# One unrolled token-block program in place of four staged loops after attention

## The edit

The four phases become one unrolled program over units (group of feature tiles, token block, feature tile). Down products of 3 to 5 feature tiles (7 Taylor terms) accumulate in PSUM before X is added once; down products of the coded SwiGLU follow the gate and up products three units later, half of them after each of the two. The low part of the hidden values (`low`) moves from VectorE to GpSimd. GpSimd no longer scales or splits coded weights; VectorE does. The norm of a token block is made while the neighbouring stage runs, and experts of the first three blocks run between units of the last SwiGLU, which now has one bank for gate and one for up. The routing takes its two weights from the difference of the top two logits. Of the two functions `leave` the first is ScalarE's, the second VectorE's; `left` is TensorE's wait for a bank to be empty.

```diff
-class BlockNorm:
...
+GROUPS0 = ((0, 1, 2, 3, 4), (5, 6, 7, 8), (9, 10, 11, 12, 13))
+GROUPS1 = ((0, 1, 2), (3, 4, 5), (6, 7, 8, 9))
+UNITS0 = [(h, b, i) for h, tiles in enumerate(GROUPS0) for b in range(4) for i in tiles]
+UNITS1 = [(h, b, i) for h, tiles in enumerate(GROUPS1) for b in range(4) for i in tiles]
+N0, N1 = len(UNITS0), len(UNITS1)
+QT0, QF1 = N0, N0 + 4 * (G + 1)
...
+NORM_AT = {first + t: (L, t) for L, first in ((1, 0), (2, 5), (3, 10), (4, 46), (5, 51)) for t in range(4)}
+STATS_AT = {(2, 0): 2, (2, 1): 3, (3, 0): 7, (3, 1): 8, (4, 0): 44, (4, 1): 45, (5, 0): 49, (5, 1): 50,
+            (6, 0): 54, (6, 1): 55}
+FUSE_AT = {45: 0, 52: 1, 53: 2, 55: 3}
...
+def bank_order(m):
+    if m >= 2 and m % 2 == 0 and m // 2 - 1 in NORM_AT:
+        return (1, 2, 3, 0)
+    return (0, 1, 2, 3)
+class TokenPhase:
...
+        def total(m):
+            pool.wait_ge(self.s_tv, 2 * m + 2)
+            t = self.T[:, m % 4]
+            nc.gpsimd.tensor_tensor(t[:, 0, :], t[:, 0, :], t[:, 1, :], ALU.add).then_inc(self.s_sum, 1)
+        def low(n):
+            pool.wait_ge(self.s_hh, n + 1)
+            nc.gpsimd.tensor_tensor(self.HL[:, n % 3, :], self.T[:, (2 * n + 1) % 4, 0, :],
+                                    self.HH[:, n % 3, :].bitcast(F32), ALU.subtract).then_inc(self.s_hlp, 1)
...
+        for n in range(N0):
+            if n >= 1:
+                total(2 * n - 1)
+            for L in (2, 3, 4, 5):
+                if STATS_AT[L, 1] == n - 1:
+                    power(L)
+            if n >= 2:
+                low(n - 2)
+            total(2 * n)
+        total(2 * N0 - 1)
+        low(N0 - 2)
+        low(N0 - 1)
...
+        def leave(n, g):
+            m = 2 * n + g
+            for p, k in enumerate(bank_order(m)[0:2]):
+                act.wait_ge(self.s_gu, 4 * m + p + 1)
+                if n >= 2:
+                    if g == 0:
+                        act.wait_ge(self.s_h, n - 1)
+                    else:
+                        act.wait_ge(self.s_hlp, n - 1)
+                c = UNITS0[n][2] * 8 + g * 4 + k
+                nc.scalar.activation(self.T[:, m % 4, p, :], PB[k][:, :], ACT.Identity, scale=self.sgu[:, c:c + 1]
+                                     ).then_inc(self.s_ta, 1)
+        def split(q, src, ready, count):
+            act.wait_ge(ready, count)
+            if q >= 3:
+                act.wait_ge(self.s_dn, q - 2)
+            nc.scalar.copy(self.HH[:, q % 3, :], src).then_inc(self.s_hh, 1)
...
+        for n in range(N0):
+            leave(n, 0)
+            if n in NORM_AT:
+                norm(*NORM_AT[n])
+            for i in range(F0 // P):
+                if FIRST0[i] - 1 == n:
+                    codes(i)
+                if FIRST0[i] + 1 == n:
+                    down_high(i)
...
+            leave(n, 1)
+            act.wait_ge(self.s_sum, 2 * n + 1)
+            nc.scalar.activation(self.T[:, 2 * n % 4, 0, :], self.T[:, 2 * n % 4, 0, :], ACT.Silu
+                                 ).then_inc(self.s_silu, 1)
+            if n in NORM_AT:
+                high(*NORM_AT[n], 0)
+            if n >= 1:
+                split(n - 1, self.T[:, (2 * n - 1) % 4, 0, :], self.s_h, n)
...
+        def leave(n, g):
+            m = 2 * n + g
+            for p, k in enumerate(bank_order(m)[2:4]):
+                dve.wait_ge(self.s_gu, 4 * m + p + 3)
+                dve.wait_ge(self.s_ta, 2 * m + p + 1)
+                c = UNITS0[n][2] * 8 + g * 4 + k
+                t = self.T[:, m % 4, p, :]
+                nc.vector.scalar_tensor_tensor(t, PB[k][:, :], self.sgu[:, c:c + 1], t, ALU.mult, ALU.add
+                                               ).then_inc(self.s_tv, 1)
+        def times_up(n):
+            dve.wait_ge(self.s_silu, n + 1)
+            dve.wait_ge(self.s_sum, 2 * n + 2)
+            t = self.T[:, (2 * n + 1) % 4, 0, :]
+            nc.vector.tensor_tensor(t, t, self.T[:, 2 * n % 4, 0, :], ALU.mult).then_inc(self.s_h, 1)
+        def add(q, js):
+            v, b = VISIT[q][0:2]
+            for j in js:
+                if j < 3:
+                    dve.wait_ge(self.s_acc, 3 * v + j + 1)
+                else:
+                    dve.wait_ge(self.s_dn, q + 1)
+                x = X[:, 4 * b + j, :]
+                nc.vector.tensor_tensor(x, x, PB[4 + j][:, :], ALU.add).then_inc(self.s_xa, 1)
...
+        for n in range(N0):
+            if n >= 4 and VISIT[n - 4][3]:
+                add(n - 4, (2, 3))
+            leave(n, 0)
+            if n >= 1:
+                times_up(n - 1)
+            leave(n, 1)
+            if n in NORM_AT:
+                low(*NORM_AT[n], 0)
+            if n >= 3 and VISIT[n - 3][3]:
+                add(n - 3, (0, 1))
...
-def coded_swiglu_phase(nc, X, PB, ident, XTH, XTL, gu_in, d_in, gu_scale, d_scale):
...
+        def left(m, k):
+            p = bank_order(m).index(k)
+            if p < 2:
+                pe.wait_ge(self.s_ta, 2 * m + p + 1)
+            else:
+                pe.wait_ge(self.s_tv, 2 * m + p - 1)
+        def down(q, js=range(4)):
+            v, b, first, last = VISIT[q]
+            if q < QT0:
+                i = UNITS0[q][2]
+                hi, lo = self.DH[i % 6], self.DL[i % 6]
+                if js[0] == 0:
+                    if FIRST0[i] == q:
+                        pe.wait_ge(self.s_dl, i + 1)
+                    pe.wait_ge(self.s_hlp, q + 1)
+            elif q < QF1:
+                m = (q - QT0) % (G + 1)
+                hi, lo = self.FH[m], self.FL[m]
+                if b == 0:
+                    pe.wait_ge(self.s_fl, m + 1)
+                pe.wait_ge(self.s_hlv, q - QT0 + 1)
+            else:
+                i = UNITS1[q - QF1][2]
+                hi, lo = self.EH[i % 4], self.EL[i % 4]
+                if FIRST1[i] == q - QF1:
+                    pe.wait_ge(self.s_el, i + 1)
+                pe.wait_ge(self.s_hlv, q - QT0 + 1)
+            for j in js:
+                if first and v > 0:
+                    pe.wait_ge(self.s_xa, 4 * (v - 1) + j + 1)
+                c = slice(j * P, (j + 1) * P)
+                ins = three_pass(nc, PB[4 + j][:, :], (self.HH[:, q % 3, c], self.HL[:, q % 3, c]),
+                                 (hi[:, :], lo[:, :]), first, last)
+                if j == 3:
+                    ins.then_inc(self.s_dn, 1)
+                elif last:
+                    ins.then_inc(self.s_acc, 1)
...
+        for n in range(N0):
+            h, b, i = UNITS0[n]
+            for g in range(2):
+                m = 2 * n + g
+                if g == 0 and FIRST0[i] == n:
+                    pe.wait_ge(self.s_q, i + 1)
+                if g == 0 and h == 0 and i == 0:
+                    pe.wait_ge(self.s_xlo, 4 * b + 4)
+                for k in bank_order(m):
+                    if g == 0 and k == 0 and n >= 1 and n - 1 in NORM_AT:
+                        L, t = NORM_AT[n - 1]
+                        pe.wait_ge(self.s_xlo, 4 * L + t + 1)
+                    elif m >= 1:
+                        left(m - 1, k)
+                    nc.tensor.matmul(PB[k][:, :], self.Q[i % 6][:, g, k, :], self.XTH[:, b, k, :],
+                                     start=True, stop=False)
+                    nc.tensor.matmul(PB[k][:, :], self.Q[i % 6][:, g, k, :], self.XTL[:, b, k, :],
+                                     start=False, stop=True).then_inc(self.s_gu, 1)
+                if g == 1 and n in NORM_AT:
+                    left(m, 0)
+                    turn(*NORM_AT[n], 0)
+                if n >= 3:
+                    down(n - 3, (0, 1) if g == 0 else (2, 3))
+        down(N0 - 3)
+        up(0)
+        down(N0 - 2)
+        gate(0)
+        down(N0 - 1)
+        for b in range(4):
+            for m in range(G + 1):
+                down(QT0 + 7 * b + m)
+                if b < 3 and m == 2:
+                    up(b + 1)
+                if b < 3 and m == 4:
+                    gate(b + 1)
...
+        for u in range(1, N1):
+            for a in range(2):
+                swiglu(u, a)
...
+            down(QF1 + u - 1)
...
+        weighed(2, range(4), 3, 2)
+        down(QF1 + N1 - 1)
+        pe.wait_ge(self.s_htl, 3)
+        output(2, 0, 3)
+        output(2, 1, 2)
+        pe.wait_ge(self.s_silu, N0 + N1)
+        output(2, 2, 0)
+        pe.wait_ge(self.s_h, N0 + N1)
+        output(2, 3, 1)
+        for t in range(4):
+            pe.wait_ge(self.s_xa, 4 * 27 + t + 1)
+            turn(11, t, 4 + t)
+        pe.wait_ge(self.s_y, 12)
+        for t in range(4):
+            hidden(3, t, 2 + t // 2)
+        for pair in range(2):
+            pe.wait_ge(self.s_xhi, 4 * 11 + 4)
+            weighed(3, (2 * pair, 2 * pair + 1), 4 + pair, 4 + pair)
+        for pair in range(2):
+            pe.wait_ge(self.s_htl, 4 + pair)
+            for t in (2 * pair, 2 * pair + 1):
+                output(3, t, (6, 7, 0, 1)[t])
...
-def swiglu_phase(nc, X, PB, XTH, XTL, gu_in, d_in):
...
```

(321 more changed lines are left out.)

1118 lines of the change are left out of this document (433 added, 685 removed).

## The computation

```python
x = x + _L0_attn_ref(_layernorm(x, axis=-1), ...)   # 32 heads of 16, rotary, causal
x = x + _L0_ffn_ref(_layernorm(x, axis=-1), ...)    # int4 codes x group scales, SwiGLU, 1792 features
x = x + _L1_attn_ref(_layernorm(x, axis=-1), ...)   # Taylor terms m=0..6 plus a SwiGLU of 1248 features
x = x + _L1_ffn_ref(_layernorm(x, axis=-1), ...)    # 8 rank-16 experts, top 2 by softmax
return x
```

## The kernel as it stood

| | us |
|---|---|
| median of 3 runs | 1502.56 (1496.83 to 1503.87) |
| span of the profiled execution | 1502.1 |
| TensorE busy | 1374.9 (92%) |
| VectorE / ScalarE / GpSimd busy | 987.1 / 751.8 / 324.5 |
| ScalarE eviction of a coded group (L802) | mean 0.690 |
| VectorE eviction of a coded group (L863) | mean 0.745 |
| one 512-column add into X (L903) | mean 0.686 |

### Profiler output for the unedited kernel

How to read it: one execution, slowest core, us unless ns; L and a number is a source line. 1 busy time by engine, 2 the same in 40 slices (tenths; PEclk the granted TensorE clock), 3 DMA queues, 4 the chain that set the end, 5 groups by cost and what they waited for, 6 DMA issues and landing times. The chain is left out here.

```text
span 1502.1 us, 23416 instructions
## 1 busy us (share of the span) xinstructions
PE 1374.9 (92%) x8176; PEld 1115.6 (74%) x8176; DVE 987.1 (66%) x1743; ACT 751.8 (50%) x1524; POOL 324.5 (22%) x215
## 2 busy tenths in 40 slices
PE   4999999999999768999999999789979999999976
PEld 4888888888888546776776776567768888888864
DVE  6888888888787667778778778667413332333346
ACT  4767677677777557547547457353122212221152
POOL 4010010100110026447447357100010111101010
PEclk9999999999999879999999999899989999999988
DMA  3200000000000021101101000110020000100003
GB/s 147 84 1 2 0 0 0 0 0 0 0 0 1 1 86 43 43 15 56 42 14 56 31 11 0 32 32 1 0 84 14 28 28 15 41 0 1 1 15 112
DMA packets 12881, 38.95 MB, mean 26 GB/s; under 512 B 1952, under 2 KB 2336, under 8 KB 12320
## 3 DMA queue, kind: packets, MB, share of 16 engines
q1 hardware_dynamic: 12832, 38.30, 7.4%
HBM read 34.10 MB, written 4.19 MB: 25 GB/s over the span
## 5 line engine op out<-in xcount | busy, mean ns | idle before, releaser
L773 POOL TENSOR_TENSOR cU<-cU,cW 128x512 f32<-128x512 f32 x112 | 182.5, 1629 | 179.7 <-DVE cW L863 179.7
L929 PE MATMUL PB<-XTH,Q 128*128 128x512 f32 x448 | 189.2, 422 | 28.7 <-DVE cU L863 16.3
L802 ACT ACTIVATE cT<-PB,cturn_act 128x512 f32<-128x512 f32 x224 | 142.2, 690 | 102.1 <-PE PB L931 101.8
L330 ACT ACTIVATE PR<-PB,nmx 128x128 f32<-128x128 f32 (+1 forms) x512 | 174.3, 430 | 36.2 <-DVE nmx L421 33.9
L931 PE MATMUL PB<-XTL,Q 128*128 128x512 f32 x448 | 178.5, 398 | 0.0
L929 PEld LDWEIGHTS PB<-XTH,Q 128*128 128x128 f32 x448 | 85.3, 190 | 83.5 <-DVE cU L863 21.8
L1045 DVE TENSOR_TENSOR HFb<-PB,SGb 128x512 f32<-128x512 f32 x40 | 27.7, 692 | 174.6 <-ACT SGb L1024 174.6
L421 DVE TENSOR_REDUCE nmx<-PB 128x2 f32<-128x512 f32 (+1 forms) x192 | 128.5, 684 | 18.0 <-PE PB L524 10.0
L63 PE MATMUL PB<-XTH,GUHb 128*128 128x512 f32 x320 | 125.6, 393 | 8.2 <-POOL GULb L1003 8.2
L268 POOL TENSOR_TENSOR RA<-RA,RB 128x512 f32<-128x512 f32 x32 | 45.0, 1406 | 391.8 <-DVE RB L396 391.8
L64 PE MATMUL PB<-XTL,GUHb 128*128 128x512 f32 x320 | 125.4, 392 | 0.0
(11 more groups left out here) (202 smaller groups left out, 3295.0 us busy)
## 6 DMA issues: line engine op xcount, KB each, us to landing
craw<-in_gu SPq DMA_DIRECT2D x14, 512.0 KB, 3.2
rawb<-in_gu SPq DMA_DIRECT2D x10, 512.0 KB, 3.5
X<-in_x SPq DMA_DIRECT2D x8, 512.0 KB, 3.2
out<-eY SPq DMA_DIRECT2D x8, 512.0 KB, 2.8
craw<-in_d SPq DMA_DIRECT2D x7, 512.0 KB, 3.3
cscl<-in_sd SPq DMA_DIRECT2D x7, 512.0 KB, 4.1
X<-in_wqkvo SPq DMA_DIRECT2D x3, 1024.0 KB, 6.6
rawb<-in_d SPq DMA_DIRECT2D x5, 512.0 KB, 3.5
```

Of the source, the lines that this page charges most:

```text
L330: ins = nc.scalar.activation(PR[:, j, h * w:(h + 1) * w], SC[j][:, h * w:(h + 1) * w], ACT.Exp, bias=nmx[:, j, h:h + 1])
L773: nc.gpsimd.tensor_tensor(U[:, s % 2, g, :], U[:, s % 2, g, :], W[:, g, :], ALU.add).then_inc(s_sum, 1)
L802: nc.scalar.activation(T[:, g, k, :], PB[k][:, :], ACT.Identity, scale=scale(turn_act, s, g, k)).then_inc(s_t, 1)
L929: nc.tensor.matmul(PB[k][:, :], Q[:, slot, g, k, :], XTH[:, k, tok], start=True, stop=False)
```

## Measured

Change in run time: -4.3%.

The kernel after takes 1436.8 us (median of 4 runs, 1435.56 to 1437.74) against 1502.78 before: 66.0 us less, a ratio of 0.9569 (95% interval 0.9554 to 0.9584). The time forecast was 1412 us.

What follows compares the result with a forecast made beforehand. TensorE was taken to bind: 546 us of attention, 788 for 3488 matmuls, about 35 for transposes and small products less 8, 10 for first units, 30 for the last chain, 11 of stalls: 1412 us, 1390 to 1450 8 times in 10.

Steps and rivals of the forecast that it cites:

- seams and experts would be filled: Seams at 955 to 990 and 1080 to 1116 us take the neighbour stage's work; three quarters of experts under last SwiGLU.
- the last block's chain of norm, routing, output and store: At the kernel's end: the last block's chain stays alone, about 30 us.
- TensorE would bind there with little slack: Coded stage: a unit costs TensorE 28 matmuls, 6.3 us, against about 4.1 on ScalarE, 5 on VectorE, 4.9 on GpSimd.
- the danger named: Coded stage: shared memory access stretches a unit from 6.3 to 8.2 us, losing 106 us; kernel ends at about 1518 us.
- VectorE's product: Coded stage, per unit: one product on VectorE of 1.08 us, beside four evictions of 0.745.
- 10 us for the first units: First units, which have no down products to fill in: about 10 us added.
- 11 for stalls: About 11 us of stalls added to the sum, not placed at any one stretch.
- the 48 additions in place of 112: Coded stage: VectorE's additions cut from 112 to 48, leaving it about 5 us a unit against TensorE's 6.3.

## Review

### Why the prediction was right in kind and 25 us too low

The main cause of the gain is that work which ran alone at the seams now lies under products of TensorE. 66.0 us went (1502.8 to 1436.8). TensorE's waits at the two seams, before the Taylor stage and before the second SwiGLU, fell from 27.0 to 2.0 us, and the stretch behind the last SwiGLU down product from 68.9 to 26.8. Two runs put a part of it back: with the expert blocks all behind the last SwiGLU the kernel took 1456.6 us (19.8 of the gain), and with the first two Taylor norms behind the coded stage 1456.8 (20.0, of which a wait of 10.3 us belongs to that run's own order of work). The shorter routing alone isn't seen: with the expert blocks last, the end took 70.0 us with it and 68.9 in the kernel before. A third part is seen in the traces only: the 8.2 us in which TensorE waited for GpSimd's split of the first SwiGLU weights, with a granted clock of 0.68 there, are gone, since that split now falls into the Taylor stage. The forecast said that seams and experts would be filled; that holds.

The end. The forecast kept about 30 us for the last block's chain of norm, routing, output and store. It took 26.8 us. Right.

The coded stage. The forecast was that TensorE would bind there with little slack, 6.3 us for a unit (one feature tile with one block of 512 tokens). That holds for a steady unit, 6.35 us, and the danger named, a loop through GpSimd that stretches a unit to 8.2 (a figure given without a row), didn't come: GpSimd was busy 59.1 of 88 us in the steady stretch. VectorE's product was cheaper than taken, 0.70 us, not 1.08.

What failed is the step that allowed 10 us for the first units and 11 for stalls. The coded stage alone lost 40 against the pace of TensorE, 19 more than allowed, which is most of the 25 us; the rest is spread over small terms and wasn't traced. So the stage shrank by only 10 us from before (415.9 to 411.2, of which 5.4 are Taylor products moved into it), where the forecast left it some 30 less. The prediction priced steady units and didn't ask how weights come in when a group of tiles begins: three to five tiles must be fetched, scaled, split and cast within as many units, through two staging places and through the same in-order queues that empty the banks. With SyncE's queue reordered, so that the codes are fetched before the queue waits for the place of the down weights, the kernel took 1425.1 us: 11.7 of the 25 us. On top of that, with the first five down weights neither scaled nor split by VectorE, it took 1416.5: 8.6 less (about 6.6 by the ratios to the kernel before, as it ran on another chip), within 5 us of the forecast. That run leaves out work which the result needs, so it shows where the time goes: TensorE's waits for VectorE to empty banks, in the first 80 us of the stage, fell from 11.8 to 4.4 us.

Fewer additions. The forecast counted the 48 additions in place of 112 as slack on VectorE, not as time. With 96 additions the kernel took 1445.8 us, 9.0 more, though steady units stayed at 6.35 us: the additions cost time only where VectorE is late, at the starts of groups and beside norms. So keeping sums longer in PSUM is a minor part of the gain.

What the runs leave open: the four parts, 19.8, 20.0, 8.2 and 9.0, make 57 of 66 us, and they needn't add up exactly. The rest, such as the low part's move to GpSimd and the fewer additions of the second SwiGLU, wasn't tried apart.

### What to carry to other kernels

Read a tuned kernel's profile for the stretches in which TensorE waits at a lower clock, and fill those with work of the neighbour stage; a busy share of 92% hid 66 us here. When stages are merged, price the start of each weight group by itself: put a fetch that frees the next step ahead of a wait that it doesn't need, since a queue in order passes one wait on to every transfer behind it. Accumulating longer in PSUM pays where the engine that adds is late, and not where TensorE already runs without a pause.

### What the runs showed of the hardware

VectorE's and GpSimd's operations lengthen each other where both read SBUF. In the kernel after, VectorE's product of down codes and scales, both read from SBUF, took 0.68 us in four of fourteen cases and 1.75 to 1.79 in the other ten. In the four GpSimd was idle or began 0.16 us after VectorE. In the ten GpSimd had begun 0.43 to 0.52 us earlier, and the product ended about 0.55 us after GpSimd's operation did. So the later of the two seems to wait for the end of the earlier. Here three operations overlap:

```profile
706.63 1.67 POOL L793 TENSOR_TENSOR tT<-tT 128x512 f32<-128x512 f32 x1 [1.51 <-DVE tT L1050]
707.06 1.78 DVE L1072 TENSOR_TENSOR tSC<-tRDI,tSC 128x512 f32<-128x512 int32 x1
...
708.26 1.75 POOL L797 TENSOR_TENSOR tHL<-tT,tHH 128x512 fp32r<-128x512 f32 x1
...
716.32 1.30 POOL L793 TENSOR_TENSOR tT<-tT 128x512 f32<-128x512 f32 x1 [4.40 <-DVE tT L1050]
```

The last row is GpSimd's sum beside operations of VectorE that read PSUM: 1.30 us, against 1.67. The weight work is thus dearer than its own 0.68 us wherever GpSimd has begun before it. The Trainium skill, page "GPSIMD Engine Reference", section 1 (Specifications), says that GpSimd shares its SBUF interfaces with VectorE, with contention for VectorE's instructions that have two SBUF inputs; the trace agrees, 0.68 against 1.78 us.

TensorE's lower level shows behind a long gap. After the 8.2 us wait of the kernel before, at 1104 us, the first dozen products follow each other every 0.43 us, at a granted clock of 0.50, which is the level of 1.2 GHz; eight us later, at full clock, every 0.23:

```profile
1104.00:1108.00 4.00, 3.81 (x9) 3.05 (x10) 0.00 (x0) 1.64 (x2) 4.00 (x3) 0.50 0.70 150
...
1112.00:1116.00 4.00, 4.00 (x20) 3.30 (x19) 1.39 (x2) 1.22 (x2) 0.00 (x0) 1.00 0.00 0
```

So such a gap costs its length and this too, here about 2 us (eleven products at 0.20 more).
